# Clearing four side tables: from GpSimd in the first projection to SyncE in a loop of the dense part

**Profiler page.** The page is one execution under the profiler, slowest core; times in us unless marked ns, Lnnn a source line. Parts: engine busy times, 40 slices in busy tenths (PEclk is TensorE's granted clock), DMA queues, the critical chain, the costliest instruction groups (busy, mean ns, idle before and its releaser), DMA issues. The chain is left out here.

```text
span 14248.6 us, 262806 instructions
## 1 busy us (share of the span) xinstructions
PE 9778.3 (69%) x50542; PEld 8212.0 (58%) x50543; DVE 9408.0 (66%) x33123; ACT 4372.9 (31%) x11434; POOL 9271.1 (65%) x8716
## 2 busy tenths in 40 slices
PE   3566665698777775444444454569999999990897
PEld 1555555545666665344444444457777777770786
DVE  4667677766555555555555555568777778788898
ACT  2111111242000000211111111246666666661673
POOL 2777777203777775688888888537777777771113
PEclk9888888897555555666666666789999999995998
DMA  5444444254333333555555555545555555551995
GB/s 185 124 127 129 128 128 128 83 202 158 106 107 107 104 107 101 83 70 70 70 70 70 69 70 70 115 134 145 146 145 145 145 145 146 145 146 54 248 239 141
DMA packets 2084145, 1747.51 MB, mean 123 GB/s; under 512 B 655256, under 2 KB 1809529, under 8 KB 2069371
## 3 DMA queue, kind: packets, MB, share of 16 engines
q0 software_dynamic: 485696, 722.14, 25.3%
q1 hardware_dynamic: 1534906, 965.68, 24.2%
q10 hardware_dynamic: 63360, 57.70, 1.4%
HBM read 1280.80 MB, written 525.27 MB: 127 GB/s over the span
## 5 line engine op out<-in xcount | busy, mean ns | idle before, releaser
L1465 POOL DMA_INDIRECT scratch_side<-e_sums,e_index x1760 | 2771.9, 1575 | 549.1 <-issue 524.9
L1182 POOL DMA_INDIRECT e_msg<-scratch_hw,e_gidx x1760 | 1676.1, 952 | 1322.5 <-ACT e_gidx L1220 786.5
L580 POOL DMA_INDIRECT e_kv<-scratch_kv,e_gidx x1760 | 1734.3, 985 | 690.2 <-issue 510.3
L1960 POOL DMA_INDIRECT e_skv<-scratch_skv,e_gidx x1760 | 1751.8, 995 | 647.7 <-issue 546.9
L1480 PE MATMUL e_ps_j<-e_same,e_collect 128*128 128x128 f32 x3520 | 896.4, 435 | 1795.2 <-DVE e_same L1531 1795.2
L1480 PEld LDWEIGHTS e_ps_j<-e_same,e_collect 128*128 128x128 f32 x3520 | 767.3, 321 | 1915.1 <-DVE e_same L1531 1673.1
L1997 PE MATMUL e_ps_h<-l_kvq,e_spread 128*128 x3520 | 1508.1, 510 | 106.7 <-issue 60.5
L1210 PE MATMUL e_ps_a<-e_msg,e_collect 128*128 128x128 f32 x3520 | 904.0, 438 | 650.3 <-issue 358.4
L614 PE MATMUL e_ps_a<-e_vals,e_collect 128*128 128x152 f32 x3520 | 666.5, 340 | 890.6 <-DVE e_vals L701 887.4
L1210 PEld LDWEIGHTS e_ps_a<-e_msg,e_collect 128*128 128x128 f32 x3520 | 785.3, 328 | 685.1 <-issue 393.6
L614 PEld LDWEIGHTS e_ps_a<-e_vals,e_collect 128*128 128x128 f32 x3520 | 552.9, 217 | 1003.4 <-issue 523.9
(11 more groups left out here) (334 smaller groups left out, 23275.0 us busy)
## 6 DMA issues: line engine op xcount, KB each, us to landing
e_srow<-scratch_srcrow SPq DMA_DIRECT2D x440, 256.0 KB, 3.4
scratch_v<-e_vo SPq DMA_DIRECT2D x440, 256.0 KB
s_vin<-scratch_v SPq DMA_DIRECT2D x440, 256.0 KB, 4.2
scratch_hw<-m_hw SPq DMA_DIRECT2D x98, 1024.0 KB, 4.2
e_attr<-scratch_attr SPq DMA_DIRECT2D x1760, 34.0 KB
scratch_attr<-in_attr SPq DMA_DIRECT2D x68, 832.0 KB
e_dlr<-scratch_dlrow SPq DMA_DIRECT2D x440, 128.0 KB, 3.2
e_dlr<-scratch_dlrow ACTq DMA_DIRECT2D x440, 128.0 KB, 3.1
```

Of the source, the lines that this page charges most:

```text
L580: pool.indirect_dma_start(out=kv[:, b % KB, u, :], out_offset=None, in_=dram.kv, in_offset=bass.IndirectOffsetOnAxis(ap=gidx[:, b // KB, b ...
L1182: pool.indirect_dma_start(out=msg[:, b % KB, u, :], out_offset=None, in_=dram.hw, in_offset=bass.IndirectOffsetOnAxis(ap=gidx[:, b // KB, ...
L1465: pool.indirect_dma_start(out=dram.side[u], out_offset=bass.IndirectOffsetOnAxis(ap=index[:, b % KB, u:u + 1], axis=0), in_=sums[:, b % KB ...
L1960: pool.indirect_dma_start(out=skv[:, b % B3, u, :], out_offset=None, in_=dram.skv, in_offset=bass.IndirectOffsetOnAxis(ap=gidx[:, b // B3, ...
```

**Starting point.**

| what | value |
|---|---|
| kernel before, median of 3 runs | 14250.11 us |
| the profiled execution's own time | 14250.64 us |
| its span | 14248.6 us |
| TensorE busy, share of the span | 9778.3 us, 69% |
| VectorE busy | 9408.0 us, 66% |
| GpSimd busy | 9271.1 us, 65% |
| ScalarE busy | 4372.9 us, 31% |
| moved by DMA | 1747.51 MB, mean 123 GB/s |
| mean granted clock of TensorE | 0.784 |

**Reference program.**

```python
h = jnp.maximum(_layernorm(x, axis=-1), 0.0)
# layer 0: projections, edge attention, then the dense part
Q = (h @ Wq.T).reshape(N, N_HEADS, D_HEAD)
K = (h @ Wk.T).reshape(N, N_HEADS, D_HEAD)
V = (h @ Wv.T).reshape(N, N_HEADS, D_HEAD)
...
wV = jax.ops.segment_sum(V[src] * s, dst, num_segments=N)
z = jax.ops.segment_sum(s, dst, num_segments=N)
h_attn = (wV / (z + 1e-06)).reshape(N, D_MODEL)
x = h_attn @ Wo.T + bo
x = h + x
x = _batch_norm(x, bn1_w, bn1_b)
y = jax.nn.relu(x @ W1.T + b1) @ W2.T + b2
y = x + y
y = _batch_norm(y, bn2_w, bn2_b)
...
# layer 1: the dense products that its edges gather from
hW = jnp.einsum('nd,tdf->tnf', feats, W_edge) + b_edge[:, None, :]
msg = hW[etypes, src]
...
# layer 2: the sum that the side tables hold
side_embed = jax.ops.segment_sum(w[:, None] * x[col], row, num_segments=n)
```

**Change tried.**

`project_qkv` no longer has a GpSimd program. In `mix_0` GpSimd zeroes the tile at the start, and SyncE issues the 36 clearing transfers, one after each of the first 36 times that the middle loop's `xc` is ready, ahead of the first loads of `x` for the last loop. The bytes, the tile and the semaphore that `edges_2` waits for stay as they were.

```diff
--- before.py
+++ after.py
@@ -348,7 +348,7 @@
     return table[:, j * 2 * P:(j + 1) * 2 * P].rearrange("f (w p) -> f w p", w=2)
 
 
-def project_qkv(nc, keep, dram, x, wqkv, q, zero):
+def project_qkv(nc, keep, dram, x, wqkv, q):
 
     ctx = ExitStack()
     st = Stage(nc, ctx, "qkv")
@@ -390,10 +390,6 @@
                 for k in range(3):
                     sp.wait_ge(hT_out[k], 16 * len(range(k, HT, 3)))
                     sp.wait_ge(kv_out[k], 16 * len(range(k, HT, 3)))
-
-            @block.gpsimd
-            def _(pool):
-                clear_tables(pool, nc, dram, zero)
 
             @block.vector
             def _(dve):
@@ -735,7 +731,7 @@
     link(nc.vector.tensor_tensor(shift[:], offset, shift[:], ALU.subtract))
 
 
-def mix_0(nc, keep, dram, ins, nodes):
+def mix_0(nc, keep, dram, ins, nodes, zero):
 
     ctx = ExitStack()
     st = Stage(nc, ctx, "m0")
@@ -782,8 +778,17 @@
             return x.rearrange("p (w d) -> p w d", w=2)
 
         with nc.Block() as block:
+            @block.gpsimd
+            def _(pool):
+                nc.gpsimd.memset(zero[:], 0.0).then_inc(dram.zero_made, 1)
+
             @block.sync
             def _(sp):
+                def clear(i):
+                    W = (NW + 1) * D // 9
+                    flat = dram.side[i // 9].rearrange("(p w) d -> p (w d)", p=P)
+                    sp.dma_start(flat[:, i % 9 * W:(i % 9 + 1) * W], zero[:]).then_inc(dram.cleared, 16)
+
                 def load_hT(j):
                     after(sp, y_ready, j, 4)
                     sp.dma_start(hT[:, j % 4], flat_pair(dram.hT, j)).then_inc(hT_in[j % 4], 16)
@@ -816,6 +821,10 @@
                 sp.dma_start(bt[:], ins["L1_b"]).then_inc(wt_in, 16)
                 for j in range(4, HT):
                     load_hT(j)
+                sp.wait_ge(dram.zero_made, 1)
+                for i in range(9 * GS):
+                    after(sp, xc_ready, i)
+                    clear(i)
                 for j in range(4):
                     load_x(j)
                 store_x1(0)
@@ -1299,18 +1308,6 @@
                     ks = windows[b % 2].load(TG - UT + b)
                     for u in range(GS):
                         add_sum(ks, TG // UT - 1, b, u)
-
-
-def clear_tables(pool, nc, dram, zero):
-
-    W = (NW + 1) * D // 9
-    made = dram.zero_made
-    nc.gpsimd.memset(zero[:], 0.0).then_inc(made, 1)
-    pool.wait_ge(made, 1)
-    for table in dram.side:
-        flat = table.rearrange("(p w) d -> p (w d)", p=P)
-        for i in range(9):
-            pool.dma_start(flat[:, i * W:(i + 1) * W], zero[:]).then_inc(dram.cleared, 16)
 
 
 def mix_1(nc, keep, dram, nodes, hp):
@@ -2982,9 +2979,9 @@
             nodes = cols.sb("nodes", [P, (NW + 1) * AC0])
             with ExitStack() as c0:
                 q = Stage(nc, c0, "l0").sb("q", [P, (NW + 1) * D])
-                project_qkv(nc, keep, dram, ins["x"], ins["L0_gnn_Wqkv"], q, zero)
+                project_qkv(nc, keep, dram, ins["x"], ins["L0_gnn_Wqkv"], q)
                 edges_0(nc, keep, dram, q, nodes)
-            mix_0(nc, keep, dram, ins, nodes)
+            mix_0(nc, keep, dram, ins, nodes, zero)
             edges_1(nc, keep, dram, nodes, ins["attr"])
             with ExitStack() as c2:
                 hp = Stage(nc, c2, "l2").sb("hp", [P, (NW + 1) * D])
```

**Effect.** The edit hardly moved the run time (-0.42%).

The changed kernel takes 14189.33 us (median of 5 runs, 14185.81 to 14192.97), the kernel before 14250.11 us (median of 5 runs, 14238.89 to 14254.16). The ratio is 0.9958 with a 95% interval of 0.9946 to 0.9970, so some 61 us less (43 to 77 us by the interval). The two profiled executions have spans of 14248.6 and 14190.9 us, 57.7 us apart.

The account below looks back on a forecast made before the run. The prediction took DMA traffic to bound the first projection for its first third. From 14250 us it took 50 us saved there and added 1 us for the middle loop: about 14201 us, range 14186 to 14222 us.

Parts of the forecast that it names:

- The projection's undisturbed pace: First projection without clears: one pair of windows per 2.26 us, so 49 pairs take 111 us instead of 161 us.
- The middle loop as a free place: First layer's dense part: the middle loop waits for no transfer, x loads come some 30 us early; cost 0 to 5 us.
- The forecast's rival: Middle loop: SyncE's queue drains clears at about 190 GB/s, x loads delayed, about 14230 us; chance of within 0.2%: 0.08.
- The sum: Whole kernel: 14250 - 50 + 1 = about 14201 us, the edge stage behind the projection keeping its work.
- The projection's term: First projection: moving the clears out of this stretch on the path saves 161 - 111 = 50 us.

**Why the prediction was right, and where it was off.**

**The outcome and its cause.** The kernel went from 14250 to 14189 us because 26 MB of clearing no longer compete with the first projection for the DMA engines. The statistics of the projection's 49 pairs spanned 160.8 us with the clears and 110.2 us without them, 50.6 us less. With GpSimd still issuing the clears, but in the middle loop, the span was 110.5 us and the kernel 50 us faster than before (14208.5 against 14258.4 us); with half of the clears left in the projection the span was 133.5 us. So it is the place and the bytes that count.

**The projection's undisturbed pace.** The prediction took it from a window of the kernel before in which the clears were already through: 133 TensorE instructions in 50 us, six to a pair, 2.26 us a pair, 111 us for 49. Measured: 110.2 us. This step carried the forecast, and it works wherever a disturbance ends inside the stage. Adding or subtracting bytes at peak rate would have been less good: 26 MB at 408 GB/s are 64 us, but 50.6 us were lost, since the projection got ten of its pairs through in the meantime.

**What exactly was lost.** It is two things of about equal size. With the clears spread evenly over the 49 pairs the span was 136.0 us, 26 us above the undisturbed one, at a full DMA share. Issued at once, they cost another 25 us: a small store waited up to 23.8 us to land, against 7.0 us when spread and 3.7 us without clears, TensorE did 14 instructions in 20 us instead of 42, and afterwards the DMA share fell to 0.68, unused. The prediction left out one part of how the time was lost: SyncE, which issues the projection's loads and stores, needed 3.0 us to issue one while the burst drained, 0.87 us with the clears spread and 0.44 us without clears. With three to a pair it was busy issuing for 51.4 of 52.4 us of the burst, and the pairs could not come faster. TensorE's granted clock also fell, to 0.53 to 0.67; what that added is not taken apart. The Trainium skill, "DMA: Bandwidth & Descriptors", section "Issuing engines are not separate DMA queues", says that transfers of all issuing engines end up on the same 16 DMA engines and interleave there. The trace agrees: SyncE's stores were slowed by GpSimd's clears.

**The middle loop as a free place.** The prediction held that the loop waits for no transfer, that one clear per pair would be absorbed, and that the loads of x queued behind would be some 30 us early: a cost of 0 to 5 us. Measured: the loop took 99.9 us (100.6 before), the last clear went out 76.6 us after the first, the x loads were 31 us early, and the whole dense part took 762.4 us (760.3 before). With all 36 clears issued at once there the kernel took 14193.5 us beside 14258.4 us before, so not even the pacing is needed. The forecast's rival, a SyncE queue that drains at under half of 408 GB/s, fell: 412 to 414 GB/s were seen in the burst. For the rate the same page of the Trainium skill, section "Where 436 GB/s comes from", gives 435 GB/s as the ceiling of the ports; the trace stays under it. The same section of the Trainium skill says that between HBM and SBUF the memory's side binds at about 358 GB/s; these clears, from SBUF to DRAM on one core, ran above that, and the measurement decides.

**The step that was mis-sized.** The sum said 49 us less, 14201 us, and 61 us were measured (43 to 77 by the interval). The projection's term was right within 1 us, so what the sum put at nothing, a change in all the rest, was off, by 12 us in the medians and 7 us between the two profiles. The measured time lies only 3 us above the lower end of the range of 14186 to 14222 us. Between the profiles, 1.8 us are an earlier start of the projection, which two kernels that still clear there show as well, and 5.5 us lie in the sums of layer 3 (785.2 to 779.7 us), ten milliseconds behind the change and with the same work; the dense part grew by 2.1 us. The first edge stage, with the same instructions, took from 2243 to 2259 us in the eight traces. This is the size by which single executions differ, and the kernel before has 15 us between its own fastest and slowest of five. Whether some of the 12 us comes from GpSimd no longer issuing the clears stays open. Three times SyncE issued them in the middle loop, and the kernel gained 61, 65 and 64 us over the kernel before on the same chip; with GpSimd issuing them there it gained 50 and 55 us, with overlapping intervals. The traces do not bear this out: from the start of the dense part to the end, the two versions took 11647.5 and 11647.3 us on one chip and 11604.2 and 11606.1 us on another, but the GpSimd ones are of executions that were the fastest of their kernels.

**What to carry to other kernels.**

Bulk transfers that nothing waits for soon, such as clearing a table, belong into a stretch whose DMA share is near zero; look there for what the queue's next loads are needed for, and when. If they must stay where others use DMA, spread them: here the same 26 MB cost 26 us spread and 51 us at once. The undisturbed pace of a stage can often be read from the kernel before, from the windows behind the end of the disturbance.

**What the runs showed of the hardware that was not expected.**

GpSimd's memset of the zero tile, which moved along, held up VectorE. In the kernel before, VectorE's first instruction of `mix_0` takes 570 ns (first fence); in the kernel after, it starts with the memset and takes 1649 ns (second fence, a timeline: start, length, instruction).

```profile
L1019 DVE TENSOR_SCALAR m_rec<-cols_nodes x1: 570/570/570, 2639.9 to 2639.9; 128x784 f32<-128x784 f32 x1
```

```profile
2584.60 1.27 POOL L783 MEMSET cols_zero<- 128x1408 f32 x1 [12.98 <-POOLq L71]
2584.64 1.65 DVE L1028 TENSOR_SCALAR m_rec<-cols_nodes 128x784 f32<-128x784 f32 x1 [1.44 <-PEq L71]
```

VectorE ends 0.42 us after the memset does. The kernel with half of the tables in the projection, whose memset runs there, has 569 ns at this place; the four other traces with the memset in `mix_0` have 1649 to 1651 ns. The Trainium skill, "SBUF — State Buffer", section "Who interferes with whom", describes a pair of ports that VectorE and GpSimd share under an exclusive lock while VectorE runs in a two-port mode, which `tensor_scalar` can enter; the later one blocks. The trace agrees in that VectorE, 0.04 us later, was held 1.08 us, though not for all of the memset's remaining 1.23 us; that it ran in such a mode is not shown. The 1.08 us are about half of what the dense part grew by.

Issuing a transfer became slow while many were under way. When SyncE issued the 36 clears at once, an issue took 1260 ns in the median and 3334 ns at most, against 320 ns in the median with one per pair. In the projection of the kernel before, where GpSimd's clears were the ones under way, SyncE's issue of a 128 KB load took up to 4624 ns, with 373 ns in the median over the stage. GpSimd's own issue of a clear took 531 ns in the median, at once or one per pair.
